# The last two steps of the division in three graph convolutions: from GpSimd to VectorE

**Profiler page.** How to read it: one execution, slowest core, us unless ns; L and a number is a source line. 1 busy time by engine, 2 the same in 40 slices (tenths; PEclk the granted TensorE clock), 3 DMA queues, 4 the chain that set the end, 5 groups by cost and what they waited for, 6 DMA issues and landing times. The chain is left out here.

```text
span 1774.4 us, 22262 instructions
## 1 busy us (share of the span) xinstructions
PE 1648.8 (93%) x8872; PEld 1185.8 (67%) x8872; DVE 907.2 (51%) x2003; ACT 536.2 (30%) x929; POOL 337.1 (19%) x273
## 2 busy tenths in 40 slices
PE   8999997999999989989896899589999999998897
PEld 6767665666566667869674877477866565546784
DVE  8765677554586664651545254748331113385601
ACT  1221126544525521221652265232011211221320
POOL 0000004605124003322431244112200000322220
PEclk9999998999999989989998999679989899899899
DMA  6578786334021014212002000013040100302200
GB/s 227 212 265 290 281 292 226 121 109 148 1 80 40 0 56 164 71 44 70 1 1 95 1 2 1 0 48 125 1 134 15 35 25 0 90 1 102 95 1 29
DMA packets 44178, 155.38 MB, mean 88 GB/s; under 512 B 5894, under 2 KB 9290, under 8 KB 38716
## 3 DMA queue, kind: packets, MB, share of 16 engines
q1 hardware_dynamic: 42718, 152.44, 24.6%
q10 hardware_dynamic: 1356, 1.51, 0.4%
HBM read 141.87 MB, written 12.07 MB: 87 GB/s over the span
## 5 line engine op out<-in xcount | busy, mean ns | idle before, releaser
L463 PE MATMUL PS<-hot_src,hot_dst 128*125 128x447 bf16 (+5 forms) x1570 | 221.7, 300 | 7.2 <-DVE hot_src L282 5.8
L463 PEld LDWEIGHTS PS<-hot_src,hot_dst 128*125 128x125 bf16 x1570 | 180.4, 137 | 64.5 <-issue 20.0
L64 PE MATMUL PS<-part_w_high,part_x_high 128*128 128x512 f32 (+1 forms) x392 | 148.5, 379 | 4.3 <-DVE all_X L1483 2.3
L64 PE MATMUL PS<-part_w_low,part_x_high 128*128 128x512 f32 (+1 forms) x392 | 146.6, 374 | 0.0
L64 PE MATMUL PS<-part_w_high,part_x_low 128*128 128x512 f32 (+1 forms) x392 | 146.0, 372 | 0.0
L1564 POOL TENSOR_TENSOR part_w_low<-all_W,part_w_high 128x2048 fp32r<-128x2048 f32 x19 | 89.6, 4719 | 247.2 <-ACT part_w_high L1559 247.2
L64 PE MATMUL PS<-all_W,part_h_columns 128*125 128x512 f32 x240 | 105.2, 593 | 1.2 <-POOL part_h_columns L1046 1.2
L64 PEld LDWEIGHTS PS<-part_w_high,part_x_high 128*128 128x128 f32 x392 | 74.6, 190 | 20.0 <-issue 4.0
L280 DVE TENSOR_SCALAR hot_dst<-iota,ids 128x625 bf16<-128x625 f16 x157 | 59.7, 380 | 53.9 <-PE PS L463 53.9
L64 PE MATMUL PS<-relation_counts,part_gated 125*128 125x313 f32 x320 | 84.6, 426 | 0.0
L64 PEld LDWEIGHTS PS<-part_w_high,part_x_low 128*128 128x128 f32 x392 | 74.5, 190 | 14.0
(11 more groups left out here) (421 smaller groups left out, 3272.9 us busy)
## 6 DMA issues: line engine op xcount, KB each, us to landing
all_W<-in_basis SPq DMA_DIRECT2D x32, 2048.0 KB, 8.3
all_W<-in_L_gnn_mw SPq DMA_DIRECT2D x6, 2048.0 KB, 8.8
all_W<-in_L_ffn_W_exp SPq DMA_DIRECT2D x8, 1024.0 KB, 6.6
all_W<-in_L_ffn_experts SPq DMA_DIRECT2D x8, 1024.0 KB, 6.5
all_W<-in_lora_fc SPq DMA_DIRECT2D x8, 1024.0 KB, 8.9
mixed_dram<-all_W SPq DMA_DIRECT2D x2, 2048.0 KB, 15.2
all_W<-mixed_dram SPq DMA_DIRECT2D x2, 2048.0 KB, 8.9
late<-in_L_gnn_cw SPq DMA_DIRECT2D x3, 1024.0 KB, 5.3
```

Source lines behind the costliest of these rows:

```text
L64: last = pe.matmul(out, lhsT, rhs, start=(n == 0), stop=(n == len(pairs) - 1))
L463: return pe.matmul(PS[0:P, bank, at:at + end - first], hot_dst[:, slot, m * P:(m + 1) * P], hot_src[:, slot, first:end], start=(c == first ...
```

**Timings so far.**

| what | value |
|---|---|
| median of 3 runs | 1779.25 us |
| the profiled execution's own time | 1776.25 us |
| its span in the profile | 1774.4 us |
| TensorE busy (matmul) | 1648.8 us, 93% |
| VectorE busy | 907.2 us, 51% |
| ScalarE busy | 536.2 us, 30% |
| GpSimd busy | 337.1 us, 19% |
| mean granted TensorE clock | 0.948 of full speed |

**Task.**

```python
def _genconv(x, src, dst, t, w1, b1, lg, lb, w2, b2):
    m = jax.nn.relu(x[src]) + EPS
    z = m * t
    zmax = ...                                   # segment_max of z, per destination
    e = jnp.exp(z - zmax[dst])
    denom = jax.ops.segment_sum(e, dst, num_segments=N)
    alpha = e / (denom[dst] + 1e-16)
    agg = jax.ops.segment_sum(alpha * m, dst, num_segments=N)
    h = agg + x
    h = jax.nn.relu(_ln(h @ w1 + b1, lg, lb))
    return h @ w2 + b2
```

**Patch.** The multiplication by r and the addition of the input columns, on 128 partitions by 314 or 312 columns, leave GpSimd's loop and stand in VectorE's loop, right behind its own two operations of the same step. GpSimd's waits for the step go, and in the first convolution it waits for all eight steps before its subtraction of the counts. 48 operations are concerned: two for each of eight steps in three convolutions.

```diff
@@ GpSimd
-                if L.before:
-                    pool.wait_ge(*L.before.at("x_columns", TILES))
-                pool.wait_ge(*L.at("own_done", 1))
-                for n in range(2 * K):
-                    c, h = divmod(n, 2)
-                    pool.wait_ge(*L.at("refined", n + 1))
-                    pool.tensor_tensor(hT[:, c, half(h)], hT[:, c, half(h)], ratio[n % 4][:, 0:width(h)], ALU.mult
-                                       ).then_inc(A["agg"], 1)
-                    pool.wait_ge(*L.at("agg", n + 1))
-                    pool.tensor_tensor(hT[:, c, half(h)], hT[:, c, half(h)], b.XT[:, c, half(h)], ALU.add
-                                       ).then_inc(A["h"], 1)
                 if L.layer == 0:
+                    pool.wait_ge(*L.at("h", 2 * K))
                     for m, first, end, k, at in PIECES:
@@ VectorE
                     dve.wait_ge(*L.at("numerators", n + 1))
                     dve.scalar_tensor_tensor(x, x, 2.0, PS[:, sum_place(c, 1, h), 0:w], ALU.add, ALU.mult
                                              ).then_inc(A["refined"], 1)
+                    dve.wait_ge(*L.at("refined", n + 1))
+                    dve.tensor_tensor(x, x, ratio[n % 4][:, 0:w], ALU.mult).then_inc(A["agg"], 1)
+                    dve.wait_ge(*L.at("agg", n + 1))
+                    dve.tensor_tensor(x, x, b.XT[:, c, half(h)], ALU.add).then_inc(A["h"], 1)
```

**Effect.**

| | before | after |
|---|---|---|
| median, 20 runs each | 1777.92 us | 1781.64 us |
| range of the runs | 1773.45 to 1782.12 | 1775.15 to 1789.08 |
| the profiled execution's own time | 1776.25 us | 1786.27 us |
| its span | 1774.4 us | 1784.5 us |
| VectorE busy | 907.2 us | 923.3 us |

A forecast was written before the change was run, and what follows sets the result against it. TensorE was taken to run nearly without a gap where the change acts, its up projection waiting for the division's seventh step. 0.6 us later per convolution made 1779.3 + 1.8 = 1781 us, between 1775.5 and 1785.5.

The forecast's parts named there:

- forecast sum: Whole kernel: 1779.3 us plus 0.6 us later per convolution, 1.8 us in three, giving 1781 us.
- VectorE falls behind in the division, and the up projection starts later: Division, each convolution: a step takes about 1.98 us on VectorE, so TensorE starts the up projection 0.6 us later.
- The length of a moved operation: Division on VectorE: about 0.45 us for 314 columns, from 0.68 us for 512; 0.49 with the hand-over.
- VectorE takes its result some tenths of a microsecond late, which TensorE does not feel: Behind the division: subtractions on W2 start about 2.3 us later; TensorE, busy with the second tile, loses nothing.
- That GpSimd's absence helps VectorE: Behind the division: the eight subtractions on W2, 6.09 us before, no longer run beside GpSimd.
- The named way to the other side: Division: a moved operation takes only 0.35 us, a step 1.8 us, the gaps go: 1778 us.

**Why the prediction was right in its class and wrong in one step.**

The change made the kernel slower by 4.1 us (2.1 to 6.0). The forecast sum was +1.8 us, below that interval. That 1781.64 us lies close to the 1781 named is luck: the kernel before, over more runs, had a median 1.3 us lower than the one the sum started from, and the loss was 2.3 us larger.

**VectorE falls behind in the division, and the up projection starts later: right.** It was forecast that a step of four operations takes 1.98 us on VectorE, that it falls behind TensorE from the first steps, whose ratios come close together, and that TensorE starts 0.6 us later in each of three convolutions, 1.8 us in all. A step took 1.95 us, against ratios 1.0 us apart in the first four. The waits ahead of the projections grew from 0.20, 0.51 and 0.51 us to 0.79, 1.04 and 1.05, that is by 1.66 us together. With the moved operations on VectorE in the last four of eight steps alone, these waits vanished in all three convolutions, so it was the backlog of the first four steps.

**The length of a moved operation: 0.45 us estimated, 0.49 measured.** The missed 0.04 us in each was made up at the end of the step, where the next step's first operation starts 0.40 us after the addition and not 0.45. The Trainium skill, "VectorE: DVE Perf Modes", section "The TRN2 errata — SBUF-src ops pay a fixed extra latency per instruction", states (N + 151)/0.96 ns for an fp32 addition of two tensors; by it an estimate for 314 columns is 484 ns, and the trace agrees with 482 to 489.

**"VectorE takes its result some tenths of a microsecond late, which TensorE does not feel": wrong, and this is the failed step.** It was read from the second convolution, where the eight subtractions on W2 behind the division take 6.09 us and leave VectorE 0.97 us idle before the projection's first result. In the first convolution the same eight took 9.06 us, because GpSimd subtracts counts beside them; with nothing moved and the counts held back until the eight were done, they took 6.10 us. VectorE had no slack there, and TensorE already stood idle for 1.73 us ahead of the first turning of the hidden rows. After the change VectorE took the projection's first result 1.85 us later, counted from the projection's start: the eight began 1.26 us later and took 0.59 us longer. TensorE's wait grew by the same 1.85 us, to 3.58.

**The main cause of the measured outcome** is that wait in the first convolution, +1.85 us, with the +1.66 us of the three gaps beside it: 3.5 us of the measured 4.1. With the change made in the first convolution alone the kernel lost 3.0 us (1.2 to 4.8), and in the other two alone 1.1 (-0.9 to 3.0). With the whole change and GpSimd's counts held back until the eight subtractions were done, these took 4.90 us instead of 9.65, the wait was gone, and the kernel was at +0.7 us (-1.2 to 2.8). That hold also removes the 1.73 us which TensorE waited before the change, and made the kernel before faster too, by 3.7 us (1.4 to 6.0). With the hold in both, the change costs 4.4 us (1.3 to 7.5) where the gaps alone would make it some 1.6, so the run times do not divide the loss by themselves.

The traces do. From the start of the first convolution's projection to that of the third's, TensorE took 231.92 us before, and 5.76 more after the change, which is 2.92 of added waits there and 2.74 of half clock. With the change in the first convolution alone it took 1.96 us more (added wait 1.85), in the other two alone 1.12 more (added waits 1.04), with the whole change and the counts held 0.63 less (waits 0.65 less). So each wait lengthens the program's path in full up to there; with the 0.59 us ahead of the first projection they make the 3.5 us. That it stays in full to the program's end is not shown, as the part behind, where nothing was changed, took from 1207.5 to 1214.4 us in the profiled executions.

**That GpSimd's absence helps VectorE: right in the second and third convolutions, and without use.** The eight subtractions fell from 6.09 to 4.90 us there, but their end was not on the path. In the first convolution GpSimd was not absent, against the forecast: before, the eighth step's multiplication and addition and then the ten subtractions of counts ran beside the eight; after, the counts did so from 0.16 us behind their start. The eight took 9.65 us instead of 9.06. GpSimd had stood idle for 16.86 us ahead of these counts, which the change made wait for all eight steps; counts that start earlier were not run.

**The named way to the other side,** a moved operation of 0.35 us, did not happen; the estimate from 512 columns was too low rather than too high.

**Half clock.** In the profiled execution after, TensorE's clock fell to 1.2 GHz behind the 3.58 us wait and cost 2.7 us. In an execution of the kernel changed in the first convolution alone, the same 3.58 us were followed by the full clock. With the wait filled with three spare matmuls the clock stayed up and the kernel was still at +5.0 us (2.0 to 8.0). The difference of this kernel to the one without the filling, +0.9 us (-2.7 to 4.5), leaves room for a gain of up to 2.7 us. Half clock followed the wait in two of the three profiled executions in which it was 3.58 us or longer and not filled. So it adds to some executions; that it adds to the mean is not shown by any run time, and how much it adds there, beside the 3.5 us of waits, is open. Runs of equal mean clock differ too: at 0.949 four runs after took 1779.6 us in the mean and four of the kernel before 1776.4, at 0.951 two took 1776.2 and nine 1774.2.

**What to carry to other kernels.**

Before an operation is moved to an engine that is busy just half the time, look at what that engine does next in every place where the change acts, not in the one that was read first: here three convolutions ran the same code, and only one had its next work on the critical path. A short wait that TensorE already has can mark such a place: here 1.85 us of delay on VectorE became 1.85 us of wait on TensorE. And count an engine's period against its supplier's at the fastest burst: four ratios 1.0 us apart against a step of 1.95 us left a backlog that the last four steps, with ratios 2.9 us apart, could not work off.

**What the runs showed of the hardware.**

- Here VectorE's operations with two SBUF inputs lost heavily beside GpSimd's, and those with a PSUM input did not. An fp32 subtraction of 512 columns took 0.61 us each in a row with GpSimd still (4.90 us for eight) and 1.21 beside its subtractions (9.65 for eight); GpSimd's ten took 7.88 us behind VectorE's eight and 11.41 beside them. The multiplication of 314 columns took 1.16 us where GpSimd ran its own, and 0.49 without. The two steps with one input in PSUM took 0.48 us with GpSimd busy or idle. The Trainium skill, "SBUF — State Buffer", section "SBUF: two separate sides", states that a VectorE operation with two SBUF inputs and a GpSimd one that reads SBUF contend for a shared pair of ports, which the one that starts first holds for its whole instruction. That both engines slow down, and the PSUM operations do not, agrees with it. The sizes agree in part: apart from each other the eight and the ten add up to 12.78 us, and side by side they were over in 11.57 (334.10 to 345.67), so some of their recorded times overlapped.
- The same idle stretch of TensorE, 3.58 us behind the same work, was followed by half clock in one execution (0.57 on average from 348 to 356 us) and by full clock in another. The Trainium skill, "TensorE: Matmul & The Clock Gate", section "Part 1: The HAM clock gate", states that idleness lowers the clock and that the monitor's watch runs free of the kernel's start; by that statement equal waits can end either way, as these two did.
- One wait added on GpSimd, which holds its ten subtractions of counts back and takes no work away, made the kernel before faster by 3.7 us (1.4 to 6.0); 1.73 us of it is the wait ahead of the first turning, which was gone in its trace.
